# Attention values as rows with a column of ones, and both heads' output products added in PSUM

## What was changed

The value product is turned around: the exponentials are now the weights (128 keys by 128 queries), and a row of values with a column of ones behind it (`v_ext`, 129 columns) streams through, once for each of four query chunks. The result has queries in partitions, and its column 128 is the denominator. Three query chunks of a head share one PSUM bank, the fourth goes to a px bank. `key_sums`, `denominators` and the copy of the denominators are gone. VectorE takes reciprocals straight from PSUM, ScalarE scales the rows out (`o_scale`, four operations a head), TensorE turns them (`turned`, four transposes a head), and ScalarE copies them to `oT` as before. Since the rows are scaled already, the output products of both heads are accumulated in PSUM and added to `xc` once for each 128 tokens. The output products, the reciprocals and the loads of the scan's rows (`next_bc`) stand at other places of their queues. GpSimd sets the column of ones once in each turn.

```diff
-SEG_SIZE = {"A": 2, "XQ": 4, "F1": 4, "B": 2, "F2T": 4, "F2": 1, "C": 4, "AP": 4, "W": NG * (3 * 2 + GH), "POST": 4, "TERN": 5 * TC}
+SEG_SIZE = {"A": 2, "XQ": 4, "F1": 4, "B": 2, "F2T": 4, "F2": 1, "C": 4, "AP": 4, "W": NG * (2 + GH), "POST": 4, "TERN": 5 * TC}
...
-        v_sb = sb("v_sb", [P, NT, GW])
-        xqT = v_sb[:].rearrange("p t w -> p (t w)").bitcast(BF16).rearrange("p (c q) -> p c q", c=NC)
+        v_ext = sb("v_ext", [P, NT, GH, D + 1])
+        v_sb, v_ones = v_ext[:, :, :, 0:D], v_ext[:, :, :, D]
+        v_flat = v_ext[:].rearrange("p t h w -> p (t h w)")[:, 0:NT * GW]
...
         ctx_ssm = dsum
+        o_rows = dsum[:].rearrange("p h (t d) -> p h t d", t=NT)
...
         g_idx = view(2, 296, "b s t", b=B, s=2, t=NT).bitcast(I32)
-        hid_s = v_sb[:].rearrange("p t w -> p (t w)").rearrange("p (m q) -> p m q", m=MM)
...
 
-        W_HALF = 4
-
-        def w_at(turn_, g, k, h):
+        W_HALF = 2
+
+        def w_at(turn_, g, k):
 
 
             halves, off = turn_
-            assert off[("W", 0)] % 2 == 0 and (k < 2 or h == GH - 1)
-            return k % 2, halves["px"] + off[("W", 0)] // 2 + g * W_HALF + 1 + k // 2 + h + 1
+            assert off[("W", 0)] % 2 == 0 and k < 2
+            return k, halves["px"] + off[("W", 0)] // 2 + g * W_HALF + 2
 
         def d_at(turn_, g, h):
...
+                def next_bc(g):
+                    for i in range(GH):
+                        sp.wait_ge(hc_done[i], (b + 1) * NG + g + 2)
+                        bc_load(bc[:, i], bc_in[i], g * GH + GH + i)
+
...
-                        bank, n = w_at(turn_, g - 1, NT - 1, GH - 1)
+                        bank, n = w_at(turn_, g - 1, 1)
                         sp.wait_ge(px_full[bank], n)
                         wo_load(g)
+                    if scan and nxt is not None and not (isinstance(g, int) and g == NG - 1):
+                        next_bc(g)
                     if not (isinstance(g, int) and g == NG - 1):
                         sp.wait_ge(ps_full[1], (G + 1) * (GH * NT // 2))
                         kt_load(G + 1)
                     elif scan:
                         ctx_load(b + 1)
 
-                def next_bc(g):
-                    for i in range(GH):
-                        sp.wait_ge(hc_done[i], (b + 1) * NG + g + 2)
-                        bc_load(bc[:, i], bc_in[i], g * GH + GH + i)
-
                 if not scan:
...
                         sp.dma_start(x3[i], x3_dram[i].rearrange("(t p) d -> p t d", p=P)).then_inc(x3_in[i], 16)
                 group(0, 1)
-                if scan:
-                    next_bc(0)
                 with sp.Fori(1, NG - 1) as g:
                     group(g, g + 1)
-                    if scan:
-                        next_bc(g)
                 group(NG - 1, 0 if scan else None)
                 if b == B - 2:
...
-                    bank, n = w_at(turn_, NG - 1, 2 + i, GH - 1)
+                    bank, n = w_at(turn_, NG - 1, i)
                     sp.wait_ge(px_drained[bank], n)
+                    sp.wait_ge(o2_added[i], b * NG + NG + 1)
                 if scan:
                     wo_load(0)
...
+                _, full, _, n = at(turn_of(b, off), ("F1", NT - 1), HG - 1)
+                pool.wait_ge(full, n)
+                nc.gpsimd.memset(v_ones, 1.0).then_inc(ones_set, 1)
...
-                            nc.scalar.activation(v_sb[:, 2 * j:2 * j + 2, :].rearrange("p t w -> p (t w)"), ps[j][:], ACT.Copy).then_inc(v_out[j], 1)
+                            nc.scalar.activation(v_sb[:, 2 * j:2 * j + 2], ps[j][:].rearrange("p (t h d) -> p t h d", t=2, h=GH),
+                                                 ACT.Copy).then_inc(v_out[j], 1)
 
                     def squares(j):
...
-                    def o_out(h):
-                        act.wait_ge(po_full, G * GH + h + 1)
+                    def o_scale(G, g, h):
+                        act.wait_ge(rden_done, 2 * (G * GH + h) + 2)
+                        bank, _ = d_at(turn_, g, h)
+                        for k in range(NT - 1):
+                            nc.scalar.activation(o_rows[:, h, k], o_bank[h][:, k * (D + 1):k * (D + 1) + D], ACT.Copy,
+                                                 scale=rden[:, h, k:k + 1]).then_inc(o_scaled, 1)
+                        nc.scalar.activation(o_rows[:, h, NT - 1], px[bank][:, 0:D], ACT.Copy, scale=rden[:, h, NT - 1:NT]).then_inc(px_drained[bank], 1)
+
+                    def o_out(G, h):
+                        act.wait_ge(o_turned, G * GH + h + 1)
                         nc.scalar.activation(oT[:, h], o_bank[h][:], ACT.Copy).then_inc(o_copied, 1)
-
-                    def denominators_out(h):
-                        act.wait_ge(rden_done, G * GH + h + 1)
-                        bank, n = d_at(turn_, g, h)
-                        act.wait_ge(px_full[bank], n)
-                        nc.scalar.activation(den[:, h], px[bank][:, 0:NT], ACT.Copy).then_inc(px_drained[bank], 1)
 
                     def decays(i):
                         if scan:
...
                         mean_squares(1)
                         q_out(0)
                     else:
+                        o_out(G - 1, 0)
+                        o_scale(G - 1, g - 1, 1)
                         decays(0)
                         squares(0)
                         mean_squares(0)
+                        o_out(G - 1, 1)
                         decays(1)
                         q_out(0)
                         squares(1)
...
                     if is_first(g):
                         decays(1)
                     exps(1)
+                    o_scale(G, g, 0)
                     if is_first(g) and scan:
                         d_times_u(b + 1)
-                    for h in range(GH):
-                        o_out(h)
-                        denominators_out(h)
+                    if is_last(g):
+                        o_out(G, 0)
+                        o_scale(G, g, 1)
+                        o_out(G, 1)
                 for_groups(act, group)
                 if scan:
...
 
-                def add_out(g, k0, h):
-
-                    dve.wait_ge(rden_done, (b * NG + g) * GH + GH + h + 1)
-                    for k in range(k0, k0 + 2):
-                        if k0 and h == 0:
-                            dve.wait_ge(o2_full[k % 2], b * NG + g + 1)
-                            V.scalar_tensor_tensor(xc[:, k], ps[k % 2][:], rden[:, h, k:k + 1], xc[:, k],
-                                                   ALU.mult, ALU.add).then_inc(o2_added[k % 2], 1)
-                        else:
-                            if k0:
-                                dve.wait_ge(o2_added[k % 2], b * NG + g + 2)
-                            bank, n = w_at(turn_, g, k, h)
-                            dve.wait_ge(px_full[bank], n)
-                            V.scalar_tensor_tensor(xc[:, k], px[bank][:], rden[:, h, k:k + 1], xc[:, k],
-                                                   ALU.mult, ALU.add).then_inc(px_drained[bank], 1)
+                def add_out(g, k):
+
+                    if k < 2:
+                        bank, n = w_at(turn_, g, k)
+                        dve.wait_ge(px_full[bank], n)
+                        V.tensor_tensor(xc[:, k], xc[:, k], px[bank][:], ALU.add).then_inc(px_drained[bank], 1)
+                    else:
+                        dve.wait_ge(o2_full[k % 2], b * NG + g + 1)
+                        V.tensor_tensor(xc[:, k], xc[:, k], ps[k % 2][:], ALU.add).then_inc(o2_added[k % 2], 1)
+
+                def recip(g, h):
+                    bank, n = d_at(turn_, g, h)
+                    dve.wait_ge(o_full, (b * NG + g) * GH + h + 1)
+                    at = (NT - 1) * (D + 1)
+                    V.reciprocal(rden[:, h, 0:NT - 1], o_bank[h][:, 0:at].rearrange("p (t w) -> p t w", w=D + 1)[:, :, D]).then_inc(rden_done, 1)
+                    dve.wait_ge(px_full[bank], n)
+                    V.reciprocal(rden[:, h, NT - 1:NT], px[bank][:, D:D + 1]).then_inc(rden_done, 1)
 
                 def group(g):
-                    G = b * NG + g
-
-                    def key_sums(G, h):
-
-                        e = (G * GH + h) * NT
-                        dve.wait_ge(p_exp, e + 2)
-                        V.tensor_tensor(dsum[:, h], pT[:, h, 0], pT[:, h, 1], ALU.add).then_inc(ds_step[h], 1)
-                        for k in range(2, NT):
-                            dve.wait_ge(p_exp, e + k + 1)
-                            dve.wait_ge(ds_step[h], G * (NT - 1) + k - 1)
-                            V.tensor_tensor(dsum[:, h], dsum[:, h], pT[:, h, k], ALU.add).then_inc(ds_step[h], 1)
-
-                    def recip(h):
-                        bank, n = d_at(turn_, g, h)
-                        dve.wait_ge(px_drained[bank], n)
-                        if not is_first(g):
-                            for k in range(2, NT):
-                                if h == 0:
```

(156 more changed lines are left out.)

## The program it belongs to

```python
q = rmsnorm(xn @ Wq_h);  k = rmsnorm(ctx @ Wk_h);  v = ctx @ Wv_h      # 512 x 128 each
p = softmax(q @ k.T / sqrt(D))                                         # 512 x 512
x = x + (p @ v) @ Wo_h                                                 # summed over the heads
```

## Where the time went without the edit

| | |
|---|---|
| median of 3 runs | 1994.18 us (1993.25 to 1998.65) |
| the profiled execution | 1997.48 us, span 1995.5 us |
| mean granted TensorE clock | 0.966 |
| TensorE products busy | 1861.4 us (93%) |
| VectorE busy | 1392.2 us (70%) |
| ScalarE busy | 1046.8 us (52%) |
| GpSimd busy | 309.9 us (16%) |

### One profiled run, no edit

How to read it: one execution, slowest core, us unless ns; L and a number is a source line. 1 busy time by engine, 2 the same in 40 slices (tenths; PEclk the granted TensorE clock), 3 DMA queues, 4 the chain that set the end, 5 groups by cost and what they waited for, 6 DMA issues and landing times.

```text
span 1995.5 us, 23853 instructions
## 1 busy us (share of the span) xinstructions
PE 1861.4 (93%) x7070; PEld 1072.9 (54%) x7103; DVE 1392.2 (70%) x1775; ACT 1046.8 (52%) x2256; POOL 309.9 (16%) x189
## 2 busy tenths in 40 slices
PE   6899889899999999999999899999898999998889
PEld 2455444566655455656644565655555565644443
DVE  3799626999999479999975899999654323235542
ACT  4676425755555366555534765655444444435340
POOL 1002110121211011111200121111004010105105
PEclk8899979999999989999999899999999999999999
DMA  5265220232222212222220122323214323211435
GB/s 161 92 198 167 95 79 29 64 94 79 84 80 68 78 41 74 85 88 79 92 88 23 58 90 74 89 84 106 84 54 127 83 64 86 69 40 70 129 119 168
DMA packets 114132, 176.23 MB, mean 88 GB/s; under 512 B 12417, under 2 KB 65665, under 8 KB 113553
## 3 DMA queue, kind: packets, MB, share of 16 engines
q1 hardware_dynamic: 99408, 158.58, 24.8%
q0 software_dynamic: 13840, 15.21, 3.7%
q10 hardware_dynamic: 816, 1.57, 0.2%
HBM read 146.76 MB, written 34.87 MB: 91 GB/s over the span
## 4 chain that ended last, share of the span: by engine, by line
PE 65%; issue 17%; DVE 11%; ACT 4%; POOL 2%; DMA 1%; SPq 0%; DVEq 0%; ACTq 0%; POOLq 0%
PE ps L1889 19%; PE px L1889 15%; PE pp L1889 15%; PE pd L1889 7%; PE po L1889 6%; DVE arena L1404 3%; DVE arena L1396 2%; PE pp L2240 1%; ACT hbuf L1185 1%; DVE arena L1415 1%; ACT arena L921 1%; DVE arena L1422 1%; DVE ln_st L1425 0%; POOL ln_r L764 0%; DVE xc L1606 0%
## 5 line engine op out<-in xcount | busy, mean ns | idle before, releaser
L1404 DVE TENSOR_TENSOR_SCAN arena<-arena 128x512 f32<-128x512 f32 x256 | 294.3, 1205 | 0.6
L770 POOL TENSOR_TENSOR rms<-ssv,minus_half 128x4 f32<-128x4 f32 x64 | 154.1, 2409 | 799.4 <-ACT ssv L1161 799.4
L1185 ACT ACTIVATE hbuf<-ps,shift,rms_k 128x512 f32<-128x512 f32 x256 | 198.7, 778 | 124.3 <-PE ps L1889 116.7
L1889 PE MATMUL ps<-qkT 128*128 128x512 f32 x512 | 256.4, 613 | 6.1 <-ACT hbuf L1185 3.0
L1889 PE MATMUL pp<-wq,xnT 128*128 128x256 f32 x1024 | 237.0, 386 | 2.9 <-ACT xnT L1141 1.5
L1889 PEld LDWEIGHTS pp<-wq,xnT 128*128 128x128 f32 x1024 | 194.6, 193 | 41.9 <-issue 13.4
L1606 DVE SCALAR_TENSOR_TENSOR xc<-px,rden,xc 128x512 f32<-128x512 f32 x192 | 136.1, 739 | 85.0 <-PE px L1889 83.4
L1889 PE MATMUL px<-wo,oT 128*128 128x512 f32 x384 | 183.2, 599 | 0.4
L921 ACT ACTIVATE arena<-arena,a_neg 128x512 f32<-128x512 f32 x256 | 163.3, 710 | 15.0 <-DVE arena L1382 9.0
L1889 PEld LDWEIGHTS ps<-qkT 128*128 128x128 f32 x512 | 91.6, 194 | 132.6 <-ACT hbuf L1185 70.8
L1889 PE MATMUL po<-hbuf,v_sb 128*128 128x512 f32 x256 | 130.7, 592 | 0.0
(11 more groups left out here) (326 smaller groups left out, 2910.7 us busy)
## 6 DMA issues: line engine op xcount, KB each, us to landing
bc<-bc_dram SPq DMA_DIRECT2D x56, 512.0 KB, 4.8
wo<-in_Wo SPq DMA_DIRECT2D x32, 512.0 KB, 3.7
wq<-in_Wq SPq DMA_DIRECT2D x32, 512.0 KB, 3.4
qkT<-kt_dram SPq DMA_DIRECT2D x32, 512.0 KB, 3.5
hbuf<-in_w SPq DMA_DIRECT2D x8, 1024.0 KB, 9.7
wv<-in_Wv SPq DMA_DIRECT2D x32, 256.0 KB, 2.8
kt_dram<-xnT SPq DMA_DIRECT2D x14, 512.0 KB, 2.8
wk<-in_Wk SPq DMA_DIRECT2D x25, 256.0 KB, 2.8
```

The lines of the kernel that those rows point to most:

```text
L770: nc.gpsimd.tensor_tensor(rms[:, j], ssv[:, j], half, ALU.pow).then_inc(rms_done, 1)
L1185: nc.scalar.activation(pT[:, h, k], ps[s_use % 2][:], ACT.Exp, bias=shift[:, 0:1], scale=rms_k[:, bass.ds(G * (GH * NT) + (h * NT + k), 1) ...
L1404: V.tensor_tensor_scan(hb[i][:, e], dA[i][:, e], hb[i][:, e], 0.0, ALU.mult, ALU.add).then_inc(scan_done[i], 1)
L1889: return nc.tensor.matmul(out, lhsT, rhs, start=first, stop=last, **kw)
```

## Measured

Change in run time: -1.2%.

| | kernel before | kernel after |
|---|---|---|
| median | 1995.36 us (1993.25 to 1998.65, 4 runs) | 1970.34 us (1968.03 to 1973.37, 4 runs) |
| ratio | | 0.9875, 95% interval 0.9857 to 0.9892 |
| span of the profiled execution | 1995.5 us | 1965.9 us |
| TensorE / VectorE / ScalarE / GpSimd busy | 1861.4 / 1392.2 / 1046.8 / 309.9 us | 1831.6 / 1186.2 / 1093.0 / 238.5 us |

The kernel after is 25.0 us faster, where 12 us had been forecast; 1970.34 us is at the very low end of the forecast range. TensorE's busy time falls by 29.8 us, the profiled span by 29.6 us. VectorE's busy time falls by 206 us, far more than the span does.

A forecast was written before the change was run, and what follows sets the result against it. The prediction took TensorE's own time to bound the kernel where the change acts. Instructions at -0.55 us a pair, -18 us over 32 pairs, and +6 us at turn ends summed to about -12 us: 1982 us, range 1970 to 1994.

The forecast's parts named there:

- the turn ends: End of each of four turns: nothing covers the chain transpose, copy, output product; about 1.5 us each, +6 us.
- the TensorE terms: TensorE's instruction time per pair of heads: values, denominators and transposes, net -0.55 us, over 32 pairs -18 us.
- The denominators: TensorE, per pair of heads: sixteen one-column denominator products go, -1.6 us.
- The transposes: TensorE, per pair of heads: eight transposes come, +0.9 us.
- The values: TensorE, per pair: 16 instructions of 512 columns (6.9 us) become 64 of 129 (7.0 us), +0.15 us.
- the narrow product is bound by its weight load: TensorE: one column takes 0.10 us, all weight load, so a 129-column product should stay column-bound at 0.11 us.
- The step that failed first: Attention part before: TensorE taken as bounding, busy 178.90 of 180 us and 39.91 of 40 us in two stretches.
- VectorE's relief: VectorE loses about 7 us of some 34 per pair, so reciprocals should be ready with the first head's values.
- The step that failed second: Ends of the four turns: uncovered chain transpose, copy, output product, about 1.5 us each, +6 us.
- The strongest rival of the prediction: Each pair's turn: TensorE waits 1 us for late scaled rows, 32 us in all, 2014 us; slower by over 0.3%: 0.11.

## Looking back

### Why the prediction was right in direction and too small

**The main cause: one-column products cost TensorE as much as 128-column ones, and the change removes 16 of them a pair of heads.** They took 0.111 us each, a 128-column transpose 0.109 us. The prediction said that TensorE's own time bounds the kernel and that the 16 instructions a pair that only make the softmax denominators were its largest saving. That was right. It forecast 12 us, from 18 us saved in instructions and 6 us lost at the turn ends; 25.0 us were gained, and the median of 1970.34 us lies only 0.3 us inside the stated range of 1970 to 1994, less than the spread of its own executions (1968.03 to 1973.37). The direction and the main mechanism were foreseen; that the time fell inside the range was luck.

With these products put back into the kernel after, and everything else of the change kept, it took 2023.38 us, 53 us more than the 1970.34 us without them and 28 us more than the kernel before. With three quarters of them cut from the kernel before it took 1956.42 us, 39 us less. Their removal saves 1.78 us a pair. Against this the change pays 0.88 us for eight transposes (made twice, they brought the kernel after to 1996.98 us, its time of before) and 0.27 us for streaming the values in 129 columns: net -0.63 us. In the turn without a scan a pair goes from 34.01 to 33.38 us, just that.

**The sizes of the TensorE terms were nearly right.** Net -0.55 us a pair was forecast, -0.63 measured. The denominators were put at 1.6 us and took 1.78: the product behind a run of eight one-column ones starts 0.08 us late, which is not inside the run, and with it the eight take 0.89 us. The transposes were put at 0.9 us and take 0.88. The values were put at +0.15 us and cost +0.27: 64 instructions of 0.1116 us are 7.14 us, 16 of 0.429 us are 6.87 us, where the forecast had rounded to 0.11 and 0.43. Over 32 pairs the net is 20 us instead of 18.

That the narrow product is bound by its weight load was read from 0.10 us for one column; in the trace the weight loads of a run of them start 0.110 to 0.112 us apart. The Trainium skill, in "TensorE: Matmul & The Clock Gate", section "LDWEIGHTS (loading the stationary operand)", gives the time of the load by itself: it goes by the number of weight columns P, about P/1.2 ns, which makes an estimate of 107 ns for 128. The trace's 0.111 us agrees with it within a twentieth.

**The step that failed first: a wait that was there before was left out of the sum.** The prediction took TensorE as fully busy in the kernel before and so saw nothing to win but instructions. But the pairs that ran beside a scan took 34.27 us and those that did not 34.01: TensorE waited 0.26 us for PSUM banks that VectorE had not drained, since the additions stood behind two scans. The busy share does not show it (204.96 of 205.70 us in six pairs), because the length that the profile gives an instruction reaches about 0.16 us over the start of the next and covers a gap of that size. The idle time that it does show, 0.11 us a pair, is there in the kernel after too. In the kernel after, both kinds of pair take 33.38 us: 21 x 0.26 = 5.5 us won that were not forecast. Whether the new order or the halved number of additions does it there was not run apart. In the kernel before, with just the four additions that drain these banks moved in front of the second scan, the pairs took 34.01 us and the kernel 1988.03 us (ratio 0.9962, 0.9947 to 0.9977). With only two of them moved the wait went over to the next PSUM banks and nothing was won (1995.29 us).

**VectorE's relief brought nothing in the kernel before by being less work.** The prediction named it as what lets VectorE have the reciprocals ready in time. Four of six key sums left out of the kernel before took 16 us of VectorE work out of six pairs, and the kernel took 1995.60 us, ratio 1.0000 (0.9985 to 1.0015). The sums end before the reciprocals, which wait for TensorE's denominators: in the pairs beside a scan the second head's started 16.3 us after the pair's first score product with all sums, and just so with a third of them. What decides when the banks come free is the work behind the reciprocals, and the cut does not touch it. Whether the new handovers of the kernel after need the relief was not run.

**The step that failed second: the turn ends.** The prediction put +1.5 us at each of four turn ends, +6 us, for the chain transpose, copy, output product. The chain is there: TensorE idles 0.73 us before the output products of each head, 1.5 us in all.

```profile
621.33 0.60 PE L2203 MATMUL po<-ident,dsum 128*128 128x128 f32 x4
622.66 2.18 PE L1870 MATMUL px<-wo,oT 128*128 128x512 f32 x4 [0.73 <-issue]
624.68 1.88 PE L1870 MATMUL ps<-wo,oT 128*128 128x512 f32 x4
626.39 0.60 PE L2203 MATMUL pd<-ident,dsum 128*128 128x128 f32 x4
627.73 1.96 PE L1870 MATMUL px<-wo,oT 128*128 128x512 f32 x4 [0.73 <-issue]
...
636.89 3.42 PE L1870 MATMUL ps<-dsum,ipT 128*128 128x512 f32 x4 [1.27 <-DVE xc L1613]
```

The same place in the kernel before, whose next turn starts with the same product:

```profile
643.06 0.95 PE L1889 MATMUL pp<-ones,qk_raw 128*128 128x1 f32 x8
647.59 5.18 PE L1889 MATMUL ps<-dsum,ipT 128*128 128x512 f32 x8 [3.58 <-DVE arena L1476]
```

But at the first two of the four ends TensorE had been waiting 3.58 us for VectorE there anyway, and now waits 1.27 us. Before, VectorE worked with hardly a pause from the second head's reciprocals to the end of this wait: scan work and additions stood between. In the kernel after the scan work is done ahead of the reciprocals. What is left of the wait has another cause. VectorE sits idle for ScalarE, whose last step of the scan (`gate_silu`) now stands behind the scaling, the transposes and the second copy to `oT`. It starts 21.9 us after the last pair's first score product, where it was 17.7 us before:

```profile
627.03 0.60 ACT L1203 ACTIVATE oT<-pd 128x512 f32<-128x512 f32 x1 [3.43 <-PE pd L2203]
...
628.94 2.92 ACT L934 ACTIVATE arena<-xs,ln_nm,ln_r 128x512 f32<-128x512 f32 x4
...
631.90 2.50 DVE L1488 TENSOR_TENSOR arena<-arena 128x512 f32<-128x512 f32 x4 [10.20 <-ACT arena L934]
```

From the last pair's first score product to the next turn's first product it is 30.81 us before and 29.85 us after: 0.96 us less, where a pair's instructions alone give 0.63. The third end is another case. The wait before was 2.17 us there and is 1.27 us now, with eight one-column products that used to stand ahead of the wait behind it:

```profile
1404.44 3.58 PE L1941 MATMUL px<-ident,arena 128*128 128x128 f32 x16 [2.17 <-DVE xc L1606]
```

```profile
1377.44 1.40 PE L1870 MATMUL pp<-ones,qk_raw 128*128 128x1 f32 x8 [1.27 <-DVE xc L1613]
1378.70 3.85 PE L1922 MATMUL px<-ident,arena 128*128 128x128 f32 x16
```

Up to the transposes of `arena` this end went from 30.30 to 31.11 us, 0.81 us more, a cost of 1.44 us against the 0.63. The fourth end, with no scan behind it, went from 23.05 to 24.20 us, 1.15 us more, a cost of 1.78 us. Together 2 x (-0.33) + 1.44 + 1.78 = +2.6 us instead of +6. So the forecast size of the chain was about right where nothing hid it, and wrong at the two ends where a wait was there already. That the order of VectorE's work shortened this wait is read from the traces; it was not run by itself. The number of key sums is not the cause: with four of six cut, TensorE still waited 3.57 us there.

**The sum, put right.** -0.63 x 32 = -20.2 us of instructions, -5.5 us of waits in pairs, +2.6 us at the turn ends: -23.1 us. The medians differ by 25.0 us, and the interval of the ratio allows 22 to 29 us, so the sum is inside it, with about 2 us left over. The profiled executions differ by 25.8 us from the first pair on. The rest there, 2.7 us, lies in the work between the attention parts and behind the last, where no work was added or taken away. It goes with the granted clock: the stretch from the first turn's end to the next turn's first pair took 105.52 us at a mean clock of 0.92 before and 103.36 us at 0.95 after, the same stretch a turn later 105.64 and 105.70 us, both at 0.92. The third took 107.92 us at 0.96 and 108.97 us at 0.95, and what follows the fourth end 219.80 us at 0.96 and 218.12 us at 0.97. Why the clock fell at other places was not tested.

The strongest rival of the prediction, 1 us of waiting at the turn of each pair, did not come: beside a scan, from the third pair of a turn on, VectorE sat idle 0.5 us before the first head's reciprocals and 3.2 us before the second's, waiting for TensorE's values, and TensorE's only idle time inside a pair is the 0.11 us that it had before. The transposes made twice cost their full 0.87 us a pair, so no hidden wait was there to take them up.

### What to carry to other kernels

Count the instructions of a bound TensorE, not their columns: here a product with one column and 128 weight columns took as long as one with 128 (0.11 us), so a row sum is cheap as an extra column of a product that streams anyway. What had to be paid was the other orientation of the result: 0.27 us a pair for streaming the values in short rows, and 0.88 us for turning them, against 1.78 us saved. Compare the length of one turn of a loop in stretches that differ in one companion (here with and without the scan): a difference can be waiting that the busy share hides. And ask of such a wait for the place of the releasing work in its engine's order before asking for its amount; moved half way, it may only hand the wait to the next buffer.

### What the runs showed that was not expected

GpSimd's small operation on 128x4 elements took 2409 ns on average before and 1222 ns after, with the same operands.

```profile
603.56 3.10 POOL L770 TENSOR_TENSOR rms<-ssv,minus_half 128x4 f32<-128x4 f32 x1 [25.45 <-ACT ssv L1161]
...
603.50 2.29 DVE L1422 TENSOR_TENSOR arena<-arena 128x2048 f32<-128x2048 f32 x1
605.71 2.28 DVE L1396 TENSOR_TENSOR arena<-arena,bc 128x2048 f32<-128x2048 f32 x1
```

```profile
594.20 1.85 POOL L773 TENSOR_TENSOR rms<-ssv,minus_half 128x4 f32<-128x4 f32 x1 [26.83 <-ACT ssv L1166]
...
592.92 4.57 DVE L1416 TENSOR_TENSOR_SCAN arena<-arena 128x512 f32<-128x512 f32 x4
```

What counts is the VectorE instruction that is running when the small operation starts, and how much of it is left. In all 45 cases of the kernel before that started beside a running 2048-column product, it ended 0.86 to 0.87 us after that product, however long the product still ran. In the 24 cases of the kernel after that started beside a scan with over 0.2 us left, it ended 0.80 us after that scan. With nothing running on VectorE it took 1.01 to 1.04 us. So it waited for the end of the instruction, beside scans too. A 512-column scan takes 1.20 us and a 2048-column product 2.29 us, so the wait beside scans is shorter. With one narrow product a head in the kernel before, the average was 1044 ns. There 21 of the 64 operations started 0.10 to 0.26 us ahead of a 2048-column product, ran beside it and took 1.01 to 1.09 us. GpSimd's spans are rough, but these differences repeat to 0.01 us. The operation cost nothing here as far as the traces show: TensorE has no wait for its result in the pairs from the third on.
